# Context loads asked for at tiles given by a table, and a later start of the first Wo units

**Profile.** One profiled execution on the slowest core, in us unless ns is written; L12 is line 12 of the kernel. 1 busy time (PEld: TensorE's weight loads), 2 busy tenths in 40 slices (PEclk: granted clock), 3 DMA queues, 4 the chain that ended last, 5 costly groups with the idle time before them and its releaser, 6 DMA issues.

```text
span 2923.4 us, 45225 instructions; the slowest of 8 cores (2915.0 to 2923.4 us)
## 1 busy us (share of the span) xinstructions
PE 2825.8 (97%) x13951; PEld 1339.4 (46%) x14224; DVE 1661.5 (57%) x2636; ACT 1056.3 (36%) x1378; POOL 649.7 (22%) x546
## 2 busy tenths in 40 slices
PE   4999999999999999999999999998999999999999
PEld 2554554444444444444444444443444444444444
DVE  6853068688698688787787886885111111111111
ACT  3630145455455455455554554553000000000000
POOL 0000022222322222222223232222222222222221
PEclk9999999999999999999999999999999999999999
DMA  9965112122221222222222222256544444444442
GB/s 277 263 193 147 33 43 71 60 69 62 66 71 55 66 71 60 63 61 69 67 62 60 62 71 66 72 181 205 158 150 145 148 149 149 145 149 151 147 145 80
DMA packets 132616, 318.92 MB, mean 109 GB/s; under 512 B 29856, under 2 KB 45600, under 8 KB 131360
## 3 DMA queue, kind: packets, MB, share of 16 engines
q1 hardware_dynamic: 112032, 296.08, 33.1%
q10 hardware_dynamic: 20352, 19.93, 2.3%
HBM read 261.95 MB, written 54.00 MB: 108 GB/s over the span
## 4 chain that ended last, share of the span: by engine, by line
PE 89%; DVE 4%; DMA 2%; issue 2%; ACT 1%; SPq 0%; POOL 0%; DVEq 0%; POOLq 0%; ACTq 0%; another core or an unknown queue 0%
PE P L531 34%; PE S L593 20%; PE P L593 10%; PE P L518 7%; PE S L617 7%; PE C L646 6%; DVE sacc L842 2%; DMA st<-wo 1%; DMA wvst<-wv 1%; PE S L566 1%; PE S L608 1%; PE S L609 1%; PE C L504 1%; PE C L663 1%; ACT pT L974 1%
## 5 line engine op out<-in xcount | busy, mean ns | idle before, releaser
L531 PE MATMUL P<-big,wb 128*128 128x512 bf16 x4993 | 1309.4, 379 | 6.2
L974 ACT ACTIVATE pT<-S,sml 128x1024 bf16<-128x1024 f32 (+2 forms) x640 | 630.8, 986 | 562.6 <-PE S L617 542.4
L531 PEld LDWEIGHTS P<-big,wb 128*128 128x128 bf16 x5120 | 490.7, 98 | 535.7 <-issue 1.2
L593 PE MATMUL S<-big,wb 128*128 128x512 bf16 x2636 | 593.7, 379 | 2.7
L842 DVE TENSOR_TENSOR sacc<-sacc,pT 128x1024 f32<-128x1024 f32 x384 | 488.6, 1272 | 150.2 <-ACT pT L974 135.9
L1025 POOL TENSOR_TENSOR pT<-pT,cm 128x256 bf16<-128x256 bf16 x256 | 210.6, 824 | 949.1 <-ACT pT L974 949.0
L593 PEld LDWEIGHTS S<-big,wb 128*128 128x128 bf16 x2688 | 263.0, 98 | 317.2 <-issue 0.3
L1016 POOL CAST wb<-st 128x1024 bf16<-128x1024 f32 x156 | 244.5, 1567 | 594.5 <-ACT pT L974 442.4
L998 ACT ACTIVATE gs<-C 128x512 f32<-128x512 f32 x128 | 76.3, 597 | 818.7 <-PE C L663 799.1
L1033 POOL TENSOR_TENSOR ob<-ob,xr 128x512 f32<-128x512 f32 x128 | 191.5, 1496 | 720.9 <-DVE ob L865 697.0
L646 PE MATMUL C<-pT,vb 128*128 128x512 bf16 (+3 forms) x1264 | 337.3, 348 | 13.8 <-POOL pT L1025 10.6
(11 more groups left out here) (62 smaller groups left out, 1662.5 us busy)
## 6 DMA issues: line engine op xcount, KB each, us to landing
st<-wq SPq DMA_DIRECT2D x128, 512.0 KB, 4.3
st<-wo SPq DMA_DIRECT2D x128, 512.0 KB, 5.1
xs<-x_tok SPq DMA_DIRECT2D x64, 512.0 KB, 6.1
xr<-xT SPq DMA_DIRECT2D x128, 256.0 KB, 4.0
outT<-ob SPq DMA_DIRECT2D x128, 256.0 KB, 2.6
st<-wk SPq DMA_DIRECT2D x32, 512.0 KB, 4.2
ctxs<-ctst SPq DMA_DIRECT2D x120, 128.0 KB, 1.7
big<-ctxs ACTq DMA_DIRECT2D x24, 640.0 KB, 15.9
```

The lines of the kernel that those rows point to most:

```text
L531: mm = pe.matmul(P[u % 2][:, :], wb[i % 2][:, c * 128:(c + 1) * 128], bigc(tc, c), start=(c == 0), stop=(c == NEC - 1))
L593: mm = pe.matmul(obank(u), wb[SIDX[("o", eb)] % 2][:, c * 128:(c + 1) * 128], bigc(tc, c), start=(c == 0), stop=(c == NEC - 1))
L974: a.activation(pT[PR[n] % 4][:, e0:e1], S[n % 2][:, e0:e1], AF.Exp, bias=sml[:, C_SH:C_SH + 1], scale=ISQ).then_inc(act_d)
```

**Timings so far.**

| what | value |
|---|---|
| time, median of 3 runs | 2925.52 us (2925.51 to 2927.36) |
| profiled execution | 2924.92 us |
| its span, slowest core | 2923.4 us (cores: 2915.0 to 2923.4 us) |
| PE busy | 2825.8 us, 97% |
| VectorE, ScalarE, GpSimd busy | 1661.5, 1056.3, 649.7 us |
| the 24 context loads are issued | 1935.4 to 1978.2 us |
| one issue on ScalarE's queue | 326 ns median |
| tiles of the last head begin on TensorE | about 1969 us |
| last matmuls of its last full tile | about 2011 us |

**Computes.**

```
xn = layernorm(x)                                  # x: 8 x 2048 x 4096, float32
q, k = rope(xn @ Wq.T), rope(xn @ Wk.T)            # 32 heads of 128; 8 for k and v
v = xn @ Wv.T
attn = softmax(causal(q k.T / sqrt(128)))
s = (attn @ v, heads joined) @ Wo.T
low, scores = xn @ A.T (8 experts of rank 16), 8 * softmax(xn @ Wr.T + br)
g = silu(2 * sum over experts of (low * scores) @ B.T)
out = x + s * g
```

**Modification.** The four groups of six loads are asked for at the tiles of a table, counted from the first tile of head 30 (24 is the first tile of head 31), no longer at six tiles in a row from the end of the block's last projection. The 46 Wo matmuls of the last head are spread over its tiles 3 to 22 instead of 0 to 22.

| group | tiles before | tiles after |
|---|---|---|
| 0 | 6 to 11 | 6, 8, 10, 12, 14, 16 |
| 1 | 12 to 17 | 17, 19, 21, 23, 25, 27 |
| 2 | 18 to 23 | 29, 31, 33, 35, 37, 39 |
| 3 | 24 to 29 | 41, 42, 43, 44, 45, 46 |

```diff
 NCB = (NS - 2) // 5
+CTX_TILES = ((6, 8, 10, 12, 14, 16), (17, 19, 21, 23, 25, 27), (29, 31, 33, 35, 37, 39), (41, 42, 43, 44, 45, 46))
 CTX_AT = {}
 for _tc in range(TCH):
-    _n = U_SLOT[NU - TCH + _tc] + 1
     for _i in range(NCB):
-        CTX_AT[_n + _i] = (_tc, _i)
+        assert H_FIRST[NS - 2] + CTX_TILES[_tc][_i] > U_SLOT[NU - TCH + _tc]
+        CTX_AT[H_FIRST[NS - 2] + CTX_TILES[_tc][_i]] = (_tc, _i)
 OFILL = [[] for _ in range(NT + LAG)]
 _mm = [(u, c) for u in range(NOF) for c in range(NS - 2)]
-for _i in range(23):
-    OFILL[H_FIRST[NS - 1] + _i] = _mm[46 * _i // 23:46 * (_i + 1) // 23]
+for _i in range(20):
+    OFILL[H_FIRST[NS - 1] + 3 + _i] = _mm[46 * _i // 20:46 * (_i + 1) // 20]
 OFILL[NT - 2] = OFILL[NT - 2] + _mm[46:]
```

**Estimate beforehand.** Bound: TensorE in the last head but one, then a chain through VectorE's sums. 1.9 plus 5.9 gives 7.8 us; less about 1 us and some tenths, 6.5 us: 2919.0 us, between 2915.0 and 2924.0.

**Outcome.** About level: a run takes 0.22% less time than it did.

| | before | after |
|---|---|---|
| time, median of 14 runs each, both measured together | 2926.87 us | 2919.53 us |
| ratio | | 0.9978 (95% interval 0.997 to 0.9986) |
| profiled execution: slowest core (fastest core) | 2923.4 (2915.0) us | 2918.0 (2910.6) us |
| stretch of the change, eight cores | 85.9 to 90.5 us, mean 88.1 | 82.0 to 83.8 us, mean 82.9 |

Four of the 14 runs of each kernel fell in a slower state, in which the cores of a die show a lower granted clock; the medians in this text count them, the ratios leave them out, and so do the medians 2926.26 and 2919.33 us, which lie 6.9 us apart. The interval of the ratio is a gain of 4.1 to 8.8 us.

What follows compares the result with a forecast made beforehand.

Steps and rivals of the forecast that it cites:

- main link: Last two heads: casts wait for Wo pieces behind the burst, 33.4 us; masks behind them make TensorE wait 1.96, 2.77, 4.71 us.
- picture of the queue: Context loads: asked for every second tile, they leave one or two ahead of a Wo piece instead of a long row.
- the granted clock, which fell behind the longest wait: TensorE's clock, said to fall to 0.69 behind the 4.71 us wait for a masked tile; no gain assigned.
- the wait in the last head but one: TensorE's first wait for a masked tile, where TensorE is the bound: about 1.9 us come back.
- VectorE's idle time in the last head: Three stretches up to 2000 us: 2.6, 1.9 and 4.0 us idle, less 3 x 0.9, gives 5.9 us back.
- VectorE's undisturbed share: VectorE's idle time in the stretch behind the three disturbed ones, 0.9 us, taken off each of the three.
- ScalarE's issues in the last full tiles: Last context group's six issues, 0.33 us each, now in the last full tiles: a cost of about 1 us.
- tiles with three Wo matmuls: Last head's tiles that get three Wo matmuls instead of two: a cost of some tenths of a us.
- The later start of the Wo matmuls: Wo units of the last head start later: no cost, since TensorE has idle time there.
- The way to the slower side: Last group, 3.9 MB, about 13 us, queues with next stage's loads; fourth Wo unit waits: 2932 us; slower given 0.07.

**Why the prediction was right.**

The prediction was 2919.0 us, between 2915.0 and 2924.0, a gain of 6.5 us on the 2925.52 us it started from; the kernel took 2919.53 us. Against the kernel before, measured with it, the ratio is 0.9978, with an interval of 0.997 to 0.9986; that is a gain of 4.1 to 8.8 us. The mechanism was right in its main link; its picture of the queue was not, and the closeness of the number owes something to two errors that cancelled in part.

**The main cause.** In the old order the 24 context loads filled the DMA engines for some 50 us, and a Wo piece then took 8.7 to 11.7 us to land. GpSimd waited for it before the cast, and the masks of the diagonal tiles stood behind that cast in its program. Spreading the loads brought TensorE's waits for masked tiles from 10.0 to 0.7 us on the slowest core of each profile (means of the eight cores: 6.8 and 1.1 us), and the stretch from the D tile near the start of the last head but one to the last D tile from a mean of 88.1 to 82.9 us. That the late piece is the link, and not the full engines, was tried both ways. With the burst kept and the four late pieces not loaded, the stretch took 83.2 us at a DMA share of 1.00, and the kernel 2917.69 us against 2924.23 before (ratio 0.997). With the loads spread and the same four pieces made late by loading them twice, it took 96.5 us, and the kernel 2932.92 us against 2925.06 before (ratio 1.0032). The prediction also named the granted clock, which fell behind the longest wait, and put no price on it. In the mean of the cores the clock lacked 0.40 of 1.00, added up over seven stretches of 10 us, before and 0.19 after; but with the loads spread and the Wo matmuls left as they were it lacked 0.34, and the stretch was still 4.2 us shorter than before. So most of the gain does not hang on the clock.

**What fell on which head.** The sum put 1.9 us on the wait in the last head but one, and 5.9 us on VectorE's idle time in the last head. On core 0, the slowest before, from the D tile before that first wait to the D tile behind it 15.3 us became 13.2, a gain of 2.1; from there to the last D tile 59.3 us became 54.0, a gain of 5.2. So both terms were sound for that core. The second was 0.7 us too large. It took 0.9 us idle in 10 us as VectorE's undisturbed share, but after the change VectorE is still idle 1.1, 0.9 and 2.6 us in the same three stretches (core 2, the slowest after). The reason given for taking this term from VectorE and not from TensorE's waits fits core 0, where waits for masks in the last head fell by 7.2 us (8.0 to 0.8) and 5.2 us came back. In the mean of the eight cores they fell by 4.9 us and 4.3 us came back, so how much VectorE held back was not shown by a run.

**The costs set against it did not come.** The prediction took off about 1 us for ScalarE's issues in the last full tiles and some tenths for tiles with three Wo matmuls. The last two D tiles, with the six issues between them now, are 12.3 us apart on core 0 before and after, and 12.7 and 12.6 us in the mean of the eight cores. VectorE sets the pace there on core 0: its last five sums run one behind the other, one each 1.33 us, in 6.65 us before and 6.61 us after. The later start of the Wo matmuls, which the prediction put at no cost, cost nothing. Alone it made no difference (ratio 0.9996, interval 0.9986 to 1.0006). Beside the spread of the loads the stretch was 1.0 us shorter with it (82.9 against 83.9 us) in one profiled execution of each, which the times of the two kernels do not show (ratios 0.9978 and 0.998). So a term 0.7 us too large and a cost of about 1.3 us that was not there cancelled in part, and that is luck; the interval of 4.1 to 8.8 us could not tell 6.5 from 7.8 us.

**The picture of the queue was too simple.** The prediction let a Wo piece stand behind the row of context loads, and behind one or two of them after the change. They are in two queues: from 1935 to 1995 us of the kernel before the contexts' queue took 79.1% of the engines' time and the Wo pieces' queue 16.4%, side by side. The Wo piece asked for at 1980.3 us landed at 1989.0 us, ahead of five context loads asked for before it, which landed from 1990.2 to 1999.9 us. The Trainium skill, page "DMA: Bandwidth & Descriptors", section "Issuing engines are not separate DMA queues", says that transfers started by different engines run on the same 16 DMA engines and interleave. This trace agrees, with the two shares above in the same 60 us. So the spread could not make a piece fast, only less slow: the four pieces that GpSimd had waited for took 8.7 to 11.7 us before and 5.9 to 7.6 us after, 3.5 us less each, and GpSimd still waited 17.2 us for pieces, after 33.4. Why TensorE's waits went almost to nothing all the same is where GpSimd waits:

```profile
1953.59 1.57 POOL L1018 CAST wb<-st 128x1024 bf16<-128x1024 f32 x1 [7.80 <-DMA st<-wo]
1955.13 1.91 POOL L1027 TENSOR_TENSOR pT<-pT,cm 128x256 bf16<-128x256 bf16 x2
1962.54 1.33 POOL L1018 CAST wb<-st 128x1024 bf16<-128x1024 f32 x1 [5.50 <-DMA st<-wo]
1970.99 1.81 POOL L1027 TENSOR_TENSOR pT<-pT,cm 128x256 bf16<-128x256 bf16 x2 [7.12 <-ACT pT L976]
```

These are rows of GpSimd after the change. It waits 7.80 and 5.50 us for pieces, and the masks behind still come in time: TensorE shows no wait there, and before the mask at 1970.99 GpSimd itself waits 7.12 us for ScalarE. Core 1 shows it best: its GpSimd waited 27.7 us for pieces after the change, and TensorE only 2.8 us for masks. Before the change each late piece also put off the asking for the next one, since there is one buffer. Counted from the start of the stretch, the piece behind the first late one and the three after it were asked for 2.9, 5.5, 5.9 and 8.8 us later than after the change. So the lateness went on from cast to cast, and three casts came after the moment at which a mask was due; two of them:

```profile
1954.92 1.04 POOL L1016 CAST wb<-st 128x1024 bf16<-128x1024 f32 x1 [11.20 <-DMA st<-wo]
1955.93 1.29 POOL L1025 TENSOR_TENSOR pT<-pT,cm 128x256 bf16<-128x256 bf16 x2
...
1989.13 1.44 POOL L1016 CAST wb<-st 128x1024 bf16<-128x1024 f32 x1 [7.65 <-DMA st<-wo]
1990.54 1.29 POOL L1025 TENSOR_TENSOR pT<-pT,cm 128x256 bf16<-128x256 bf16 x2
```

**The way to the slower side was not taken.** The forecast feared that the last group of contexts lands after the fourth Wo unit asks for it, at 2932 us. The last load was issued at 2004.9 us and none took over 9.6 us, so all had landed by 2014.5 us; the Wo units from 2015 us on run with no wait between them, and from the last D tile to the end core 0 took 906.1 us before and 905.9 us after.

**The slowest core.** The time is that of the slowest core, and the burst hit the cores unequally: the stretch differed by 4.6 us between cores before (85.9 to 90.5) and by 1.8 us after. Between the longest stretches the gain is 6.7 us, in the mean 5.2; on core 2 it was 2.7 us and on core 0 it was 7.4. The prediction argued from core 0 alone, the slowest of one execution. Since the slowest core sets the time, that was the core to look at, but another core would have given a smaller sum.

**What to carry to other kernels.**

A burst of loads off the critical path can reach it by way of an engine that works its program in order, waits for another load and has urgent work behind that wait; look for what stands behind a long wait for a DMA, not at the wait itself. What comes back when such a wait goes can be less than the idle time of the engine that shows it (5.2 of 7.2 us on core 0, 4.3 of 4.9 us in the mean); ask what the next bound of the stage had lost. A share of 1.00 on the DMA engines is no cost by itself: here it cost nothing that could be measured as soon as no late load had a mask behind it.

**What the runs showed that was not expected.**

A single Wo load at a time on one queue, against several context loads waiting on the other, got 16.4% of the DMA engines' time. The landing of the four pieces that GpSimd waited for moved only from 10.2 to 6.8 us in the mean when the others were spread, though the contexts' own fell from 15.9 to 6.3 us (median).

The granted clock still falls in places after the change, behind waits of TensorE for VectorE of 1.4 to 2.8 us. On the slowest core, soon behind a wait of 2.84 us, a Wo matmul takes 0.43 us to the start of the next matmul (the level of 1.2 GHz; 0.215 us elsewhere, that of 2.4 GHz), and the clock from 1970 to 1980 us is 0.83:

```profile
1973.50 0.38 PE L610 MATMUL S<-hi,ones 128*128 128x512 bf16 x1 [2.84 <-DVE lo L855]
...
1975.78 0.63 PE L595 MATMUL P<-big,wb 128*128 128x512 bf16 x1
1976.21 0.53 PE L619 MATMUL S<-qb,kb 128*128 128x256 bf16 x2
```

Cores 4, 6 and 7 had the same wait of 2.84 us and kept a clock of 1.00 from 1960 to 2010 us; their stretch was 82.0 us, that of the other five 83.1 to 83.8 us. Core 1 kept it behind this wait too, and showed 0.86 only from 1990 to 2000 us. So in this execution the dips go with about 1.1 to 1.8 us; whether they cause it, and what decides whether the clock falls behind such a wait, was not tried.
